# Between attention and experts: the choice of experts by counting, x2 started from the bank, and a new order of one-hots, lows, gates and GpSimd's splits

**Profile.** One profiled execution on the slowest core, in us unless ns is written; L12 is line 12 of the kernel. 1 busy time (PEld: TensorE's weight loads), 2 busy tenths in 40 slices (PEclk: granted clock), 3 DMA queues, 4 the chain that ended last, 5 costly groups with the idle time before them and its releaser, 6 DMA issues.

```text
span 354.4 us, 6066 instructions; the slowest of 8 cores (352.0 to 354.4 us)
## 1 busy us (share of the span) xinstructions
PE 337.0 (95%) x2126; PEld 279.1 (79%) x2126; DVE 300.8 (85%) x524; ACT 258.6 (73%) x491; POOL 123.5 (35%) x143
## 2 busy tenths in 40 slices
PE   7999999999999699999897899999999999999993
PEld 7897799998988578885455788888888888888882
DVE  2869589999999987588887999789899989989842
ACT  1645169978889999996584588588787969697820
POOL 1251118797577898889226600000000000000000
PEclk9989789999999989999989999999999999999998
DMA  6968100002000037812761999979999999999201
GB/s 161 311 137 48 46 3 0 2 0 24 26 15 17 15 34 212 273 37 87 248 200 44 298 339 339 321 251 319 328 305 339 293 325 326 332 316 313 112 0 67
DMA packets 18133, 60.78 MB, mean 172 GB/s; under 512 B 4257, under 2 KB 6321, under 8 KB 18098
## 3 DMA queue, kind: packets, MB, share of 16 engines
q1 hardware_dynamic: 15986, 59.81, 53.6%
q0 software_dynamic: 2112, 0.52, 2.7%
HBM read 61.36 MB, written 0.54 MB: 175 GB/s over the span
## 4 chain that ended last, share of the span: by engine, by line
PE 80%; DVE 7%; ACT 5%; DMA 3%; issue 2%; POOL 1%; SPq 0%; DVEq 0%; POOLq 0%
PE bank L1333 12%; PE bank L1334 12%; PE bank L1335 12%; PE bank L1387 10%; PE bank L1402 5%; PE bank L1363 5%; PE bank L1364 5%; PE bank L1365 5%; DMA w_seqT<-W_seqT 3%; ACT mask L1138 3%; PE bank L1495 2%; DVE oh L794 2%; PE bank L1468 2%; PE bank L1604 1%; PE bank L1418 1%
## 5 line engine op out<-in xcount | busy, mean ns | idle before, releaser
L684 DVE TENSOR_TENSOR up_lo<-w_raw,up_hi 128x1024 fp32r<-128x1024 f32 x62 | 78.3, 1265 | 4.1 <-ACT up_hi L1154 3.7
L1073 POOL TENSOR_SCALAR mask<-s_bc,s_big 128x256 uint8<-128x256 f32 x90 | 74.4, 826 | 16.2 <-PE bank L1387 8.9
L1138 ACT ACTIVATE mask<-s_bc,s_neg 128x256 fp8e5<-128x256 f32 x166 | 69.7, 498 | 4.8 <-PE bank L1387 4.5
L1154 ACT CAST up_hi<-w_raw 128x1024 fp32r<-128x1024 f32 x64 | 67.6, 1057 | 3.8 <-PE bank L1335 3.8
L1387 PE MATMUL bank<-uv,mask 128*128 128x198 bf16 x512 | 54.3, 251 | 2.9 <-DVE sums L636 2.9
L1387 PEld LDWEIGHTS bank<-uv,mask 128*128 128x128 fp8e5 x512 | 45.4, 98 | 13.7 <-DVE sums L636 3.7
L1333 PE MATMUL bank<-up_hi,Xe_hi 128*128 128x512 f32 x128 | 50.9, 398 | 2.1 <-DVE Xe_lo L801 2.1
L1335 PE MATMUL bank<-up_hi,Xe_lo 128*128 128x512 f32 x128 | 50.4, 394 | 0.0
L1334 PE MATMUL bank<-up_lo,Xe_hi 128*128 128x512 f32 x128 | 50.3, 393 | 0.0
L1155 ACT CAST dn_hi<-w_raw 128x512 fp32r<-128x512 f32 x64 | 40.0, 625 | 0.0
L630 DVE SCALAR_TENSOR_TENSOR mask<-mask,adj 128x256 int32<-128x256 int32 x64 | 32.1, 518 | 8.7 <-POOL mask L1073 7.3
(11 more groups left out here) (205 smaller groups left out, 666.2 us busy)
## 6 DMA issues: line engine op xcount, KB each, us to landing
w_raw<-ffn_w SPq DMA_DIRECT2D x64, 768.0 KB, 7.2
xall<-x SPq DMA_DIRECT2D x4, 512.0 KB, 7.8
xall<-x SPq DMA_DIRECT2D x2, 1024.0 KB, 15.7
s_bc<-s_rows SPq DMA_DIRECT2D x16, 128.0 KB, 3.7
w_seqT<-W_seqT SPq DMA_DIRECT2D x1, 1024.0 KB, 11.6
w_out<-W_out SPq DMA_DIRECT2D x1, 1024.0 KB
adj<-adjT POOLq DMA_DIRECT2D x4, 128.0 KB, 7.5
acc<-x SPq DMA_DIRECT2D x1, 512.0 KB
```

The costliest lines, as they stand in the source:

```text
L684: nc.vector.tensor_tensor(ul, raw_at(u)[:, 0:WUP], uh.bitcast(F32), ALU.subtract).then_inc(up_lo_ok, 1)
L1073: last = nc.gpsimd.tensor_scalar(mask[:, n % RING, k, :].bitcast(U8), s1_bc[:, h % S1_RING, :], BIG, s2_big[:, BJ * b + k, h:h + 1], ALU.m ...
L1138: last = nc.scalar.activation(mask[:, n % RING, k, :], s1_bc[:, h % S1_RING, :], ACT.Identity, scale=-1.0, bias=s2_neg[:, BJ * b + k, h:h ...
L1154: nc.scalar.copy(uh, raw_at(u)[:, 0:WUP]).then_inc(up_hi_ok, 1)
```

**Old kernel.**

| | us |
|---|---|
| median of 3 runs | 356.52 |
| the profiled execution's own time | 356.12 |
| its span on the slowest core (core 7) | 354.4 |
| spans of the 8 cores | 352.0 to 354.4 |
| busy PE / DVE / ACT / POOL | 337.0 / 300.8 / 258.6 / 123.5 |
| busy PE, 182.0 to 192.5 us (10.5) | 8.46, granted clock 0.90 |
| busy PE, 192.5 to 202.0 us (9.5) | 8.17, granted clock 1.00 |
| busy PE, 212.0 to 330.0 us (118.0) | 118.00, granted clock 1.00 |
| VectorE's choice of experts, scores copied to sel_bf (13 steps) | 181.08 to 183.75 |
| the transfers, 212.0 to 330.0 us | 317 GB/s, 97% of the DMA engines' time |

**Computes.**

```python
def _L0_gnn_ref(x, adj, W_seq, a1, a2, W_out, b_out):   # graph attention, 16 heads
    ...
    hidden = jnp.einsum('hij,jhd->ihd', attn, seq).reshape(N, D_IN)
    hidden = hidden @ W_out + b_out
    return jax.nn.elu(hidden)

def _L0_ffn_ref(x, Wg, W1, W2, W3):
    E, H, K = (8, 1024, 2)
    scores = jnp.einsum('bsd,ed->bse', x, Wg)
    topk_scores, topk_idx = jax.lax.top_k(scores, K)
    topk_probs = jax.nn.softmax(topk_scores, axis=-1)
    gating = jnp.sum(jax.nn.one_hot(topk_idx, E, dtype=x.dtype) * topk_probs[..., None], axis=-2)
    h1 = jnp.einsum('bsd,ehd->bseh', x, W1)
    h2 = jnp.einsum('bsd,ehd->bseh', x, W2)
    hidden = jax.nn.silu(h1) * h2
    expert_out = jnp.einsum('bseh,edh->bsed', hidden, W3)
    return jnp.einsum('bse,bsed->bsd', gating, expert_out)

x = x + _L0_gnn_ref(_layernorm(x), adj, ...)      # x is (2048, 512) float32; this sum is x2
x = x + _L0_ffn_ref(_layernorm(x)[None], ...)[0]
```

**Modification.** The choice of the two best experts is made by comparing each score with the seven others and counting those ahead (ties to the lower number), in place of two rounds of maximum, comparison and rank. x2 is begun with max(bank, 0) + acc, and min(exp, 1) is added last. ScalarE writes xn_hi straight from acc, ahead of xn. VectorE makes the one-hots first, then the lows of xn in two halves, the lows of Xe, and only then the gates; TensorE gathers all highs and then the lows. Unit 6 is split on VectorE in place of GpSimd, and GpSimd waits for the gates before it splits units 4 to 7. The filler matmuls go from 3 + 2 to 1 + 1. Declarations, constants, and the branch all_rows, which takes the same splits, are cut from the diff below.

```diff
--- before.py
+++ after.py
...
 PAIRS = UN // UPP
 PPE = UPE // UPP
 SPLIT_AT = {q - (3 if q < PAIRS // 3 else 2): (UPP * q, UPP * q + 1) for q in range(AHEAD // UPP, PAIRS)}
-ON_POOL = (6, 7)
+ON_POOL = (7,)
 UPR1, DNR1 = 4, 6
 OHT_RING = 3
 EPG = 2
...
 
         C_ALL = 6
         XN_ALL = 2 * RT + 4
-        SEL = 13
-        GATE_EXP = 16
-        GATED = 25
-        PLACED = 27
+        SEL = 5
+        SELECTED = 8
+        GATE_EXP = 12
+        PLACED = 14
+        GATED = 23
         V32 = lambda ap: ap.bitcast(I32)
 
 
...
                     dve.wait_ge(dn_hi_ok, u + 1)
                     nc.vector.tensor_tensor(dl, raw_at(u)[:, WUP:], dh.bitcast(F32), ALU.subtract).then_inc(dn_lo_dve, 1)
 
-            def x2(k):
+            def x2():
 
                 dve.wait_ge(less_one, 1)
-                dve.wait_ge(ez_ok, k + 1)
-                nc.vector.scalar_tensor_tensor(ez[:, k, :], ez[:, k, :], 1.0, acc[:, k, :], ALU.min, ALU.add).then_inc(x2_ok, 1)
-                dve.wait_ge(x2_ok, 2 * k + 1)
-                nc.vector.scalar_tensor_tensor(acc[:, k, :], bank[2 + k][:], 0.0, ez[:, k, :], ALU.max, ALU.add).then_inc(x2_ok, 1)
+                for k in range(RT):
+                    dve.wait_ge(proj_ready, k + 1)
+                    nc.vector.scalar_tensor_tensor(acc[:, k, :], bank[2 + k][:], 0.0, acc[:, k, :],
+                                                   ALU.max, ALU.add).then_inc(above_ok, 1)
+                for k in range(RT):
+                    dve.wait_ge(ez_ok, k + 1)
+                    dve.wait_ge(above_ok, k + 1)
+                    nc.vector.scalar_tensor_tensor(acc[:, k, :], ez[:, k, :], 1.0, acc[:, k, :],
+                                                   ALU.min, ALU.add).then_inc(x2_ok, 1)
 
             def second_norm():
 
-                dve.wait_ge(x2_ok, 2 * RT)
                 for k in range(RT):
+                    dve.wait_ge(x2_ok, k + 1)
                     nc.vector.bn_stats(bst[:, k, :], acc[:, k, :]).then_inc(xn_ok, 1)
                 for k in range(RT):
                     dve.wait_ge(xn_ok, k + 1)
...
 
             def select():
 
-                dve.wait_ge(rank_ok, E)
-                rk = rank[:].unsqueeze(1).broadcast_to([P, RT, E])
+                dve.wait_ge(tie_ok, 2)
                 dve.wait_ge(sc_ready, 1)
                 gstep(nc.vector.tensor_copy(sc[:], bank[6][:, 0:RT * E].rearrange("p (t e) -> p t e", e=E)))
+                gstep(nc.vector.tensor_tensor(above[:], sc[:].unsqueeze(2).broadcast_to([P, RT, E, E]),
+                                              sc[:].unsqueeze(3).broadcast_to([P, RT, E, E]), ALU.subtract))
+                gstep(nc.vector.tensor_tensor(above[:], above[:], tie[:].unsqueeze(1).broadcast_to([P, RT, E, E]), ALU.is_ge))
+                gstep(nc.vector.tensor_reduce(ahead[:], above[:], axis=AX.X, op=ALU.add))
+                gstep(nc.vector.tensor_scalar(sel_bf[:], ahead[:], 2.0, None, ALU.is_lt))
+                assert G[0] == SEL, G[0]
+                gstep(nc.vector.tensor_scalar(sel[:], ahead[:], 2.0, None, ALU.is_lt))
+                gstep(nc.vector.tensor_scalar(eq2[:], ahead[:], 1.0, None, ALU.is_equal))
                 gstep(nc.vector.tensor_reduce(top[:, 0, :], sc[:], axis=AX.X, op=ALU.max))
-                for r, eq in ((0, eq1), (1, eq2)):
-                    gstep(nc.vector.tensor_tensor(eq[:], sc[:], by_row(r), ALU.is_equal))
-                    gstep(nc.vector.tensor_tensor(eq[:], eq[:], rk, ALU.mult))
-                    gstep(nc.vector.tensor_reduce(top[:, 3, :], eq[:], axis=AX.X, op=ALU.max))
-                    gstep(nc.vector.tensor_tensor(eq[:], eq[:], by_row(3), ALU.is_equal))
-                    if r == 0:
-                        gstep(nc.vector.scalar_tensor_tensor(sc[:], eq[:], -3.0e38, sc[:], ALU.mult, ALU.add))
-                        gstep(nc.vector.tensor_reduce(top[:, 1, :], sc[:], axis=AX.X, op=ALU.max))
-                gstep(nc.vector.tensor_tensor(sel_bf[:], eq1[:], eq2[:], ALU.add))
-                assert G[0] == SEL, G[0]
-                gstep(nc.vector.tensor_tensor(sel[:], eq1[:], eq2[:], ALU.add))
+                assert G[0] == SELECTED, G[0]
+
+            def gap_to_first():
+
+                gstep(nc.vector.tensor_tensor(sc[:], sc[:], eq2[:], ALU.mult))
+                gstep(nc.vector.tensor_reduce(top[:, 1, :], sc[:], axis=AX.X, op=ALU.add))
                 gstep(nc.vector.tensor_tensor(top[:, 2, :], top[:, 1, :], top[:, 0, :], ALU.subtract))
-                gstep(nc.vector.tensor_tensor(top[:, 2, :], top[:, 2, :], rs[:, 3, :], ALU.mult))
                 assert G[0] == GATE_EXP, G[0]
 
             def take_places():
...
 
             def make_gates():
 
-                dve.wait_ge(gate_exp, 1)
+                gstep(nc.vector.tensor_scalar(eq1[:], ahead[:], 0.0, None, ALU.is_equal))
+                dve.wait_ge(gate_exp, RT)
                 gstep(nc.vector.tensor_scalar(top[:, 4, :], top[:, 2, :], 1.0, None, ALU.add))
                 gstep(nc.vector.reciprocal(top[:, 4, :], top[:, 4, :]))
                 gstep(nc.vector.tensor_tensor(top[:, 5, :], top[:, 2, :], top[:, 4, :], ALU.mult))
...
                 gstep(nc.vector.tensor_tensor(unit_gates[:, :, P + E:], gates[:], unit_gates[:, :, P:P + E].bitcast(F32), ALU.subtract))
                 assert G[0] == GATED, G[0]
 
-            def xn_lows():
+            def xn_low(f):
 
                 dve.wait_ge(xn_hi_ok, RT)
-                nc.vector.tensor_tensor(xn_lo[:], xn[:], xn_hi[:].bitcast(F32), ALU.subtract).then_inc(xn_lo_ok, 1)
+                dve.wait_ge(xn_done, RT)
+                o = slice(KH * P * f, KH * P * (f + 1))
+                nc.vector.tensor_tensor(xn_lo[:, :, o], xn[:, :, o], xn_hi[:, :, o].bitcast(F32), ALU.subtract).then_inc(xn_lo_ok, 1)
 
             def one_hot(e):
 
...
                         product(p)
                         if p >= 1:
                             hidden_low(p - 1)
+                        if p == 0:
+                            split_lo(6)
                         if i == 0 and e % EPG == 0 and e + EPG < E:
                             one_hot(e + EPG)
                             one_hot(e + EPG + 1)
...
             combine(NG - 1, slice(HG - 1, HG))
             split_lo(2)
             split_lo(3)
-            for k in range(RT):
-                x2(k)
+            x2()
             second_norm()
             select()
-            xn_lows()
             take_places()
             one_hot(0)
             one_hot(1)
+            gap_to_first()
+            xn_low(0)
+            look_for_crowd()
+            xn_low(1)
+            Xe_low(0)
+            Xe_low(1)
             make_gates()
-            look_for_crowd()
             split_lo(4)
-            Xe_low(0)
             split_lo(5)
-            Xe_low(1)
             is_crowded = dve.value_load(crowded[0:1, 0:1])
             with dve.If(is_crowded == 0):
                 own_rows()
...
                            allow_small_or_imprecise_dtypes=True).then_inc(place_fill, 1)
             nc.gpsimd.affine_select(out=before[:], in_=ones_bf[:], compare_op=ALU.is_ge, fill=0.0, base=-1,
                                     pattern=[[1, P]], channel_multiplier=-1).then_inc(place_fill, 1)
+            nc.gpsimd.memset(tie[:], TINY).then_inc(tie_ok, 1)
+            pool.wait_ge(tie_ok, 1)
+            nc.gpsimd.affine_select(out=tie[:], in_=tie[:], compare_op=ALU.is_ge, fill=0.0, base=0,
+                                    pattern=[[-1, E], [1, E]], channel_multiplier=0).then_inc(tie_ok, 1)
             for t in range(RT):
                 nc.gpsimd.tensor_copy(unit_gates[:, t, 0:P], ident[:]).then_inc(unit_ok, 1)
-            pool.wait_ge(x2_ok, 2 * RT - 1)
+            pool.wait_ge(x2_ok, RT)
             split_lo(3)
             pool.wait_ge(var_ok, 1)
             nc.gpsimd.tensor_tensor(rs[:, 1, :], rs[:, 0, :], minus_half[:, 0:RT], ALU.pow).then_inc(rs_ok, 1)
-            pool.wait_ge(gate_dve, PLACED)
+            pool.wait_ge(gate_dve, GATED)
             for u in range(4, AHEAD):
                 split_lo(u)
 
...
             split_hi(3)
             keep_hidT(NG - 1)
             for k in range(RT):
-                act.wait_ge(proj_ready, k + 1)
+                act.wait_ge(above_ok, k + 1)
                 nc.scalar.activation(ez[:, k, :], bank[2 + k][:], ACT.Exp).then_inc(ez_ok, 1)
             split_hi(4)
             for k in range(RT):
...
             split_hi(5)
             act.wait_ge(xn_ok, XN_ALL)
             for k in range(RT):
+                nc.scalar.activation(xn_hi[:, k, :], acc[:, k, :], ACT.Identity, scale=rs[:, 3, k:k + 1],
+                                     bias=rs[:, 4, k:k + 1]).then_inc(xn_hi_ok, 1)
+            for k in range(RT):
                 nc.scalar.activation(xn[:, k, :], acc[:, k, :], ACT.Identity, scale=rs[:, 3, k:k + 1],
                                      bias=rs[:, 4, k:k + 1]).then_inc(xn_done, 1)
-                act.wait_ge(xn_done, k + 1)
```

(57 more changed lines are left out.)

**Effect.** Change in run time: +0.66%.

The changed kernel took 359.49 us (median of 7 executions, 359.31 to 360.91), the kernel before 357.33 us in the same comparison (7 executions): ratio 1.0066, 95% interval 1.0042 to 1.0090. It is slower, by 2.2 us between the medians and by 2.4 us between the means.

A forecast was written before the change was run, and what follows sets the result against it. TensorE, busy without a gap from 212 us, was taken as the bound, the end moving with its resumption at 201.49. 356.5 us less about 0.7 gave 355.8 us, 8 in 10 between 353.3 and 357.3.

The forecast's parts named there:

- the stretch ahead of the experts would get some 3.3 us shorter: Head before the experts: first up matmul near 187.5 against 190.77, 3.3 us earlier, little of it reaching the resumption.
- the second pair of one-hots would cancel most of it: VectorE before the resumption: four one-hots took 5.33 us against 1.12, each read as waiting out one GpSimd instruction.
- 0 to 1 us would be left of it: At the resumption: 2.4 us split removed, less 1.4 later GpSimd start, less up to 1 contention; TensorE resuming near 200.9.
- the longer wait would cost nothing: TensorE before the second product: some 3 us idle in place of 0.94, also hiding a lower clock; no cost added.
- The sum: Whole kernel: 356.5 us less about 0.7 gives 355.8 us.
- the forecast's sentence on a slower outcome: Expert stream: longer idle before 201 lowers TensorE's clock and later transfers make it wait, 358.5 us; slower 0.13.
- the transfers would bear the later restart: Weight transfers to the experts: they restart about a microsecond later, which the supply should bear.

The follow-up runs named there:

- the three others: Changed kernel with GpSimd released at the crowd flag: 359.51 us; one-hots of experts 2 and 3 before the gates: 357.35 us; unit 6 back on GpSimd: 360.00 us.

**Why the prediction was wrong.**

The prediction was 355.8 us with a range of 353.3 to 357.3 and "within 0.5%"; measured were 359.49 us, slower by 0.66% than the kernel before.

**Main cause.** Two losses, one inside and one outside the traced span. Inside it, TensorE waits 4.5 us instead of 0.9 where it takes up VectorE's second product (the resumption), and then works at a lower granted clock: 0.50 to 0.73 on the mean of the next 5 us, first at the level of 1.2 GHz and then back at 2.4, where it was 1.00 before. With four idle matmuls, whose result nobody uses, put into that wait and nothing else moved, the clock stayed at 1.00 and the mean core span fell from 355.0 to 352.9 us. Outside the span, the measured time exceeded the slowest core's span by 2.9 us instead of 1.7; the same four matmuls added to a branch that is never taken brought it back to 1.7 us, with the mean core span at 355.0 us and the low clock still there. 2.1 us of clock and 1.2 us outside are 3.3 us; the spans without the clock loss are 0.9 us shorter than before (353.8 to 352.9), which leaves the 2.4 us between the means.

**That the stretch ahead of the experts would get some 3.3 us shorter** held. From the attention's end (the first filler matmul behind it) to the first up matmul it is 12.4 us instead of 15.7 on six cores. Two cores had a granted clock of 0.75 instead of 0.86 in that stretch and kept only 2.1 us of the gain.

**That the second pair of one-hots would cancel most of it** held in kind. VectorE makes these four behind its first product, while GpSimd splits weights. They took 5.17 us where four others took 1.11, and ended 0.3 us behind GpSimd's last split. Made ahead of the gates instead, before GpSimd starts, they took 1.11 us, and TensorE resumed 3.6 us sooner. Left in their place, but with GpSimd started earlier so that it had finished, they took 1.11 us too. The Trainium skill, "SBUF — State Buffer", section "SBUF: two separate sides", has VectorE and GpSimd share a pair of ports that one instruction holds to its end while the other, if it needs the pair, blocks. The trace agrees with that rule: with GpSimd started earlier, a gate step of 0.17 us lasted 2.28 us and ended within 0.04 us of GpSimd's instruction.

**That 0 to 1 us would be left of it** was mis-sized by the contention. I set 2.4 us of work taken from GpSimd against 1.4 us of later start and up to 1 us of contention. Relative to the attention's end GpSimd started 1.3 us later, but took 10.4 us (192.06 to 202.46) where it took 11.8: the 2.4 us split that went away saved 1.4. The contention was the full 1 us, the gain was nothing, and TensorE resumed 0.2 us later than before (26.6 us behind the attention's end against 26.4), on two cores 1 us later.

**That the longer wait would cost nothing** is the step that failed. The sum had an idle time of some 3 us (its own moments give 3.6) and put its cost at nothing, saying only that it would hide a lower clock ahead of it. What the wait does to the clock behind it stood only in the forecast's sentence on a slower outcome, at 358.5 us, with a chance of 0.13 for slower. The wait was 4.5 us, the clock behind it fell on all eight cores, and that cost 2.1 us. The Trainium skill, "TensorE: Matmul & The Clock Gate", section "HAM oscillation — how this bites in real kernels", describes the same pattern: a wait between bursts, and the next burst starts at the lower rate. The trace agrees (0.71 behind the wait on the slowest core).

**That the transfers would bear the later restart** held here: behind the low clock TensorE's turnings of the products come at their old pace (4.4 and 4.6 us apart), and ScalarE's one wait for weights on the slowest core (1.8 us) ends 3.6 us before TensorE resumes. With the one-hots moved ahead, 3.6 us sooner, ScalarE waited 3.9 us for weights.

**What the sum left out.** It counted the traced span as the whole time, and missed the 1.2 us outside. It also started from 356.5 us, the median of three executions, where seven gave 357.33: 0.8 us of the 3.7 us between forecast and result is the base.

Still open: where the 0.9 us come from by which the spans are shorter once the clock is kept. In the profiled executions, the only ones with a timeline, the mean core spans are equal (353.0 us before and with the idle matmuls in the wait); there the stream behind the resumption is some 0.7 us shorter (151.8 to 152.3 us against 152.6 to 153.0), and the resumption comes later by 0.2 us or by 1. Open too: why some cores lose the clock in the stretch ahead of the experts and others do not, and which step outside the span takes the 1.2 us.

**What to carry to other kernels.**

An earlier first matmul was worth nothing here, because the place where the stream closes up had not moved. The idle time added in front of such a place can have a second price, the clock behind it, and a few idle matmuls in an unavoidable wait took that price away (2.1 us of span). Two engines that block each other make a wait that moves with the order of the work: started earlier, GpSimd's splits held up the gates instead of the one-hots, and the kernel took 359.51 us in place of 359.49. Compare the measured time with the slowest core's span before explaining a change of a few tenths of a per cent by the trace.

**What the runs showed of the hardware that was not expected.**

The measured time less the slowest core's span is not constant: 1.7 us for TensorE programs with 2126 or 2128 executed matmuls, and for one of 2120 with four more in the branch that is not taken; 2.4 to 3.5 us, 2.9 on the mean, for the changed program of 2120 without them and for the three others whose TensorE program is the same. The clock behind a wait of about 4.5 us is low for stretches that differ from core to core in one execution (0.50 to 0.73 in the next 5 us), and the stretch from there to the end took 153.1 to 155.1 us on equal cores, where it took 152.6 to 153.0 before. With the wait cut to 1.1 us by idle matmuls the clock stayed at 1.00. Short steps of VectorE suffer from GpSimd as long ones do: with GpSimd started earlier, three gate steps in the way of its splits lasted 1.19 to 2.28 us, where each takes 0.17 us.
